# Eight pieces of normalised rows on one engine: GpSimd's three move to VectorE, and six of the eight move behind the first routing

## The chip, the cores and the metric

One core of one Trainium2 chip runs one launch of the kernel. The metric is device time in microseconds. Five engines work side by side, each with its own instruction stream, and meet only at semaphores: PE (TensorE: products and transposes), DVE (VectorE), ACT (ScalarE), POOL (GpSimd) and SP (SyncE, which here only issues DMAs).

## The reference, cut to what matters

128 rows of 32 steps of 128 features are normalised, shifted and scaled by a vector that depends on the row's subject, and sent through a mixture of 8 experts, two per token:

```python
h = (x - mu) * rsqrt(var + 1e-05) * ln_g + ln_b          # over the features
h_norm = (h - h.mean(1)) * rsqrt(h.var(1) + 1e-08)       # over the 32 steps
gamma, beta = split(style network of subj_emb[subject_ids])
h = h_norm * (softplus(gamma) + 1e-08) + beta
probs = softmax(h_flat @ router_w);  gates, idx = top_k(probs, 2), gates normed
hid  = relu(h_flat @ exp_w1[e] + exp_b1[e])              # 128 -> 512
eout = hid @ exp_w2[e] + exp_b2[e]                       # 512 -> 128
out  = x + sum over the two chosen experts of gate * eout
```

The kernel computes the experts only for the tokens that chose them.

## The kernel before, in words

**Tokens and chunks.** A partition holds one of the 128 rows, with its 32 steps side by side. `H` holds for each step the normalised row (128 values), its gate and its number. It is made in 8 pieces of 4 steps (`CHUNK`), each by two 128x512 instructions: `Z` times `co[CO_A]`, then plus `co[CO_C]` (`make_h` on VectorE, L607 to L610). Steps also come in 4 phases of 8 (`PHASE_T`): a phase is two pieces.

**Two routings.** `FIRST_PHASE = (0, 1, 4)`: the first routing covers phase 0 (pieces 0 and 1), the second one phases 1 to 3. For each chunk PE transposes the piece into PSUM (`turn_h`, L815), ACT copies it to SBUF (`turned_out`, L458) and PE forms its logits (`logits`, L821). `route(g)` on VectorE (L615 to L673) finds both experts, gates and the place of each token in its expert's list; for that it needs PE's counts (`counts`, L831) and ACT's exponentials (`exponentials`, with a table load). `list_tiles(g)` (L677) then works out which tile of 128 list rows belongs to which expert; PE turns the answer into a row (`list_turned`, L839), and `tiles_out(g)` (L705) puts it where the engines read it. Tiles known by the end of each phase: 9, 25, 41, and 71 in all (`TILES_BY`), so the last phase leaves 30.

**Who makes the pieces before.** VectorE makes pieces 0 to 4 (`H_DVE = 5`) straight after the coefficients, then routes. GpSimd makes pieces 5 to 7 at the same time (L343 to L347). PE takes the chunks in order, waiting for `h_ready` or `h_pool`; the counts of the first routing stand behind chunk 3 (`TURNED_AHEAD = 3`), and the first list's turn behind the last chunk's transposes.

**GpSimd's train.** After its pieces GpSimd sends each row of `H` into the experts' lists in device memory, with an indirect DMA for each step and choice (`send`, L352): 16 sends a phase, 64 in all. It waits for `place_ready` and `gate_ready` of the first routing before send 1, and of the second before send 17 (L367 to L371). 36 sends go first (`AHEAD`); after that every tile's result is scattered back to device memory by another indirect DMA (`give_back`, L384), and the other 28 sends are spread between the first 25 give-backs.

**The tile loop.** SP loads a phase's tiles once all its sends have landed (L274 to L281), and the last phase's also once the fill rows are there. PE turns a tile, makes two products (L876, L885); VectorE copies that expert's weights and adds the bias; ACT applies relu and the gate. PE, ACT and VectorE enter this loop when both lists of tiles are out. At the end SP reads the results back, VectorE adds them to `x`, and SP writes the output.

Of the kernel before, what the change touches and what calls it, by code (L numbers as in the profile page):

```python
# [15 lines left out]
B, T, D = 128, 32, 128  # L16
E, FF = 8, 512
SE, SH, S2 = 64, 128, 64
P = 128
# [7 lines left out]
T0 = [p * PHASE_T for p in FIRST_PHASE]  # L27
LOAD_T = 8
CHUNK = 4
NCH = T // CHUNK  # L30
# [8 lines left out]
TABLE_ROWS = ZEROS_AT + (E - 1) * P  # L39
AHEAD = 36  # L40
SPREAD = 25
H_DVE = 5
TURNED_AHEAD = 3
MEAN_PE, VAR_PE = 5, 5
NOWHERE = 1 << 20
RING = 16
# [26 lines left out]
def conditional_moe_kernel(nc, x, ids, ln_g, ln_b, subj_emb, hyp_w1, hyp_b1, hyp_w2, hyp_b2,  # L73
                           sty_w1, sty_b1, sty_w2, sty_b2, router_w, exp_w1, exp_b1, exp_w2, exp_b2, out):
    fp32, i32 = mybir.dt.float32, mybir.dt.int32
    ALU, ACT, AX = mybir.AluOpType, mybir.ActivationFunctionType, mybir.AxisListType

    ctx = ExitStack()
    with ctx:
# [3 lines left out]
        def sem(name):  # L83
            return ctx.enter_context(nc.semaphore(name))
# [6 lines left out]
        Z = sb("Z", [P, T, D])  # L91
        Q = sb("Q", [P, T, D])
        H = sb("H", [P, T, ROW])
# [29 lines left out]
        co = sb("co", [P, 10, D])  # L123
        CO_A, CO_C = 8, 9
# [63 lines left out]
            sem(n) for n in ("var_ready", "sd_ready", "rsd_ready", "z_ready", "z_act", "mean_ps"))  # L188
        zc_ready, sq_ready, var_ps, vt_ready, sdt_ready = (
            sem(n) for n in ("zc_ready", "sq_ready", "var_ps", "vt_ready", "sdt_ready"))  # L190
        norm_ready, h_ready, h_pool, hT_ps, hT_sb, logit_ps = sem("norm_ready"), sem("h_ready"), sem("h_pool"), sem("hT_ps"), sem("hT_sb"), sem("logit_ps")
        d_ready, exp_ready, runs_ready, count_ps = sem("d_ready"), sem("exp_ready"), sem("runs_ready"), sem("count_ps")
        second_ready = sem("second_ready")
        place_ready, gate_ready, fill_ready, list_ready, list_ps, tiles_ready = (
# [104 lines left out]
        def _(pool):  # L299
            steps = [0]  # L300

            def settle(ins):

                steps[0] += 1
                ins.then_inc(pool_step, 1)
                pool.wait_ge(pool_step, steps[0])
# [32 lines left out]
            settle(pool.iota(H[:, :, D + 1:D + 2].bitcast(i32), [[1, T], [0, 1]], base=0, channel_multiplier=T))  # L339


            pool.wait_ge(norm_ready, 1)
            for n in range(H_DVE, NCH):  # L343
                t = slice(4 * n, 4 * n + 4)
                over_t = lambda a: co[:, a:a + 1, :].to_broadcast([P, 4, D])
                settle(pool.tensor_tensor(H[:, t, 0:D], Z[:, t, :], over_t(CO_A), ALU.mult))  # L346
                pool.tensor_tensor(H[:, t, 0:D], H[:, t, 0:D], over_t(CO_C), ALU.add).then_inc(h_pool, 1)  # L347
            pool.wait_ge(h_pool, NCH - H_DVE)


            def send(t, k):
# [11 lines left out]
            def sends(which):  # L363
                for s in which:
                    p, r = divmod(s, TOPK * PHASE_T)
                    k, t = r // PHASE_T, p * PHASE_T + r % PHASE_T
                    if r == 0 and p in FIRST_PHASE:  # L367
                        g = FIRST_PHASE.index(p)
                        pool.wait_ge(h_ready, min(T0[g + 1] // CHUNK, H_DVE))
                        pool.wait_ge(place_ready, 2 * g + 2)  # L370
                        pool.wait_ge(gate_ready, g + 1)  # L371
                    if k == 1 and t % CHUNK == 0:
                        turn_over(t // CHUNK)
                    send(t, k)
# [30 lines left out]
        def _(act):  # L405
# [49 lines left out]
            def turned_out(chunks):  # L455
                for n in chunks:
                    act.wait_ge(hT_ps, n + 1)
                    act.activation(Q[:, 4 * n:4 * n + 4, :], pHT[n % 4].rearrange("p (t d) -> p t d", d=P), ACT.Copy).then_inc(hT_sb, 1)  # L458
# [12 lines left out]
            act.wait_ge(vt_ready, 1)  # L471
            act.wait_ge(b1_ps, 1)
            act.activation(B1[:, :], pB1, ACT.Copy).then_inc(b1_sb, 1)
            turned_out(range(TURNED_AHEAD))
            exponentials(0)
            turned_out(range(TURNED_AHEAD, NCH))
            exponentials(1)
            act.wait_ge(tiles_ready, GROUPS)
            act.wait_ge(b1_sb, 1)
# [33 lines left out]
        def _(dve):  # L513
# [163 lines left out]
            def list_tiles(g):  # L677
                known = FIRST_PHASE[g + 1]
                J = slice(0, known * E)
                pe_ = lambda ap: ap.rearrange("p (s e) -> p s e", e=E)  # L680
                full = min(known, PHASES - 1)
                if known == PHASES:

                    settle(V.scalar_tensor_tensor(fill_f[:, :], first[0:1, 0:E], 1.0, come[0:1, PHASES, :], ALU.add, ALU.add))
                    V.tensor_copy(fill_at[:, :], fill_f[:, :]).then_inc(fill_ready, 1)

                    V.tensor_scalar(whole_i[:, 0, full, :], come[:, known, :], float(P - 1), None, ALU.add)
                settle(V.tensor_copy(whole_i[:, 0, 0:full, :], come[:, 1:full + 1, :]))
                settle(V.tensor_scalar(whole_i[:, 1, 0:known, :], whole_i[:, 0, 0:known, :], P.bit_length() - 1, P.bit_length() - 1,
                                       ALU.logical_shift_right, ALU.logical_shift_left))  # L690
                settle(V.tensor_copy(whole[:, 1:known + 1, :], whole_i[:, 1, 0:known, :]))
                V.tensor_tensor(pe_(seg[:, 1, J]), whole[:, 0:known, :], pe_(first[:, J]), ALU.add)
                settle(V.tensor_tensor(pe_(seg[:, 0, J]), whole[:, 1:known + 1, :], whole[:, 0:known, :], ALU.subtract))
                settle(V.tensor_tensor_scan(seg_end[:, 1:known * E + 1], ones[:, J], seg[:, 0, J], 0.0, ALU.mult, ALU.add))
                V.tensor_scalar(jump[:, known * E:known * E + 1], seg_end[:, known * E:known * E + 1], -1.0, float(ZEROS_AT - 1), ALU.mult, ALU.add)
                V.tensor_scalar(passed[:, J], seg_end[:, 1:known * E + 1], at[:, 0:1], None, ALU.is_le)
                settle(V.tensor_tensor(jump[:, J], seg[:, 1, J], seg_end[:, J], ALU.subtract))
                V.tensor_tensor(steps_by[:, 1, J], passed[:, J], next_expert[:, J], ALU.mult)
                settle(V.tensor_tensor(seg[:, 2, J], jump[:, 1:known * E + 1], jump[:, J], ALU.subtract))
                settle(V.tensor_tensor(steps_by[:, 0, J], passed[:, J], seg[:, 2, J], ALU.mult))  # L700
                settle(V.tensor_reduce(tile_no[:, :], steps_by[:, :, J], AX.X, ALU.add))
                V.tensor_tensor(tile_no[:, 0:1], tile_no[:, 0:1], at[:, :], ALU.add).then_inc(list_ready, 1)


            def tiles_out(g):  # L705
                tiles = slice(0, TILES_BY[0]) if g == 0 else slice(TILES_BY[0], NT)
                dve.wait_ge(list_ps, g + 1)
                row, expert = pList[:, 0:NT], pList[:, NT:2 * NT]
                V.tensor_scalar(bias_of[:, tiles], expert[:, tiles], float(FC), None, ALU.mult)
                V.tensor_scalar(expert_of[:, tiles], expert[:, tiles], float(FF), None, ALU.mult)  # L710
                V.tensor_copy(row_of[:, tiles], row[:, tiles]).then_inc(tiles_ready, 1)
                dve.wait_ge(tiles_ready, g + 1)

            dve.wait_ge(consts, 1)
            for n in range(H_DVE):
                make_h(n)
            route(0)
            list_tiles(0)
            tiles_out(0)
            route(1)  # L720
            list_tiles(1)
# [40 lines left out]
            for c in range(NCH):  # L762
                t = slice(c * CHUNK, (c + 1) * CHUNK)
# [6 lines left out]
        def _(pe):  # L770
# [34 lines left out]


            def turn_h(n):
                if n < H_DVE:
                    pe.wait_ge(h_ready, n + 1)
                else:  # L810
                    pe.wait_ge(h_pool, n + 1 - H_DVE)
                if n >= 4:
                    pe.wait_ge(hT_sb, n - 3)
                for a in range(4):
                    last = nc.tensor.transpose(pHT[n % 4][:, a * P:(a + 1) * P], H[:, 4 * n + a, 0:D], ident[:, :])  # L815
                last.then_inc(hT_ps, 1)

            def logits(n):
                pe.wait_ge(hT_sb, n + 1)
                for t in range(4 * n, 4 * n + 4):  # L820
                    last = mm(pLogit[0 if t < T0[1] else 1][:, t * E:(t + 1) * E], Q[:, t, :], w_router[:, :], start=True, stop=True)  # L821
                return last
# [5 lines left out]
            def counts(g):  # L828
                J = slice(FIRST_PHASE[g] * E, FIRST_PHASE[g + 1] * E)
                pe.wait_ge(runs_ready, g + 1)  # L830
                mm(pCount[:, J], lower[:, :], cnt[:, 0, J], start=True, stop=True)  # L831
                mm(pCount[:, PHASES * E + J.start:PHASES * E + J.stop], ones[:, 0:P], cnt[:, 0, J],
                   start=True, stop=True).then_inc(count_ps, 1)
# [9 lines left out]
            for n in range(NCH):  # L843
                if n == T0[1] // CHUNK:
                    logits(n - 1).then_inc(logit_ps, 1)
                    turn_h(n)
                else:
                    turn_h(n)
                    if n >= 1:
                        logits(n - 1)  # L850
                if n == TURNED_AHEAD:
                    counts(0)
                if n == NCH - 1:
                    list_turned(0)
            logits(NCH - 1).then_inc(logit_ps, 1)
# [67 lines left out]
```

## Time and profile before

| | before |
|---|---|
| three timed runs | 272.10, 272.63, 272.82 us |
| median | 272.63 us |
| span of the profiled execution | 272.0 us (the page gives no other time for it) |
| PE busy | 186.6 us, 69% |
| DVE busy | 169.4 us, 62% |
| POOL busy | 154.6 us, 57% |
| ACT busy | 136.1 us, 50% |
| mean granted TensorE clock | 0.830 |

A busy share is a mean over stages that have different limits, so the stages have to be looked at one by one. L352 is line 352 of the kernel. Times count from the start of the span. In a timeline a row gives start, duration, engine, line, operation, output and inputs, and how many instructions of that kind were merged; in square brackets stands how long the engine was idle before it and what ended the wait ("issue": nothing that the profile shows).

### The profile page before, as it was taken

The numbers are of one execution on the slowest core, as the hardware profiler recorded it, in microseconds if no ns is written. First come the engines' busy times: TensorE is split into PE (matmuls) and PEld (weight loads), VectorE is DVE, ScalarE is ACT, GpSimd is POOL, SyncE is SP. The second block draws the span as 40 slices with busy tenths as digits, with TensorE's granted clock in tenths as the row PEclk, the third lists the DMA queues.
The fourth block names the chain that finished last, engine by engine and source line by source line (L and its number), as shares of the span: only waits on it lengthen the run. The fifth ranks groups of instructions, "written<-read, shape, count | busy, mean of one in ns | idle before, by whom it ended". The sixth has DMA issues, their size and how long they took to land.

```text
span 272.0 us, 6162 instructions
## 1 busy us (share of the span) xinstructions
PE 186.6 (69%) x1351; PEld 171.4 (63%) x1351; DVE 169.4 (62%) x528; ACT 136.1 (50%) x409; POOL 154.6 (57%) x186
## 2 busy tenths in 40 slices
PE   0085451869510896799994998978999999993000
PEld 0041221869510895799994997867999999993000
DVE  0698999983496564366672475544767676650383
ACT  1067830231100375387782686555877878783000
POOL 1500007606777777777777777777777775465000
PEclk9998586555555599799996899999999999999555
DMA  5689600000112443432323223232333231110797
GB/s 159 204 267 334 165 0 1 0 2 29 50 49 70 108 100 91 115 93 64 79 58 94 77 69 77 74 73 79 107 98 97 78 98 41 40 35 6 259 365 301
DMA packets 24361, 27.93 MB, mean 103 GB/s; under 512 B 4948, under 2 KB 16503, under 8 KB 24338
## 3 DMA queue, kind: packets, MB, share of 16 engines
q1 hardware_dynamic: 19394, 18.99, 25.0%
q0 software_dynamic: 4352, 8.50, 9.4%
q10 hardware_dynamic: 592, 0.20, 0.3%
q14 instruction: 17, 0.14, 0.2%
q8 instruction: 6, 0.10, 0.2%
HBM read 16.12 MB, written 12.01 MB: 103 GB/s over the span
## 4 chain that ended last, share of the span: by engine, by line
PE 33%; POOL 20%; DVE 19%; DMA 13%; issue 8%; SPq 3%; ACT 2%; ACTq 0%; POOLq 0%; DVEq 0%
PE ps L876 14%; PE ps L885 12%; POOL rows L352 12%; POOL results L384 7%; PE ps L821 3%; DMA Q<-results 3%; DVE H L610 2%; DMA se<-in_L_cond_subj_emb_dram,idx 2%; DVE H L609 2%; DMA idx<-in_itok_B_dram 2%; DMA tile_in<-rows 2%; DMA rows<-H,place 2%; PE ps L868 2%; DVE Q L579 2%; DMA results<-y,tile_in 2%
## 5 line engine op out<-in xcount | busy, mean ns | idle before, releaser
L501 ACT ACTIVATE hid<-ps,B 128x128 f32<-128x128 f32 x284 | 81.9, 368 | 57.7 <-PE ps L876 57.5
L384 POOL DMA_INDIRECT results<-y,tile_in x71 | 73.1, 1030 | 27.9 <-issue 16.8
L352 POOL DMA_INDIRECT rows<-H,place x64 | 64.6, 1009 | 29.3 <-issue 16.5
L876 PE MATMUL ps<-hT,w_tile 128*128 128x128 f32 x568 | 80.1, 287 | 0.0
L885 PE MATMUL ps<-w_tile,hid 128*128 128x128 f32 x568 | 77.1, 280 | 0.1
L876 PEld LDWEIGHTS ps<-hT,w_tile 128*128 128x128 f32 x568 | 73.1, 201 | 1.1 <-issue 0.2
L885 PEld LDWEIGHTS ps<-w_tile,hid 128*128 128x128 f32 x568 | 71.2, 197 | 0.3 <-issue 0.3
L731 DVE COPY w_tile<-W 128x512 f32 x71 | 33.2, 468 | 33.6 <-issue 33.6
L756 DVE TENSOR_TENSOR y<-ps,B 128x128 f32<-128x128 f32 x71 | 20.6, 290 | 20.6 <-PE ps L885 16.4
L508 ACT ACTIVATE y<-y,tile_in 128x128 f32<-128x128 f32 x71 | 28.6, 403 | 5.8 <-issue 1.2
L868 PE MATMUL ps<-ident,tile_in 128*128 128x128 f32 x71 | 20.6, 291 | 15.6 <-DMA tile_in<-rows 15.5
L732 DVE COPY w_tile<-W 128x512 f32 x71 | 30.9, 435 | 0.0
L746 DVE COPY hT<-ps 128x128 f32<-128x128 f32 x71 | 20.3, 286 | 13.5 <-PE ps L868 12.1
L346 POOL TENSOR_TENSOR H<-Z,co 128x512 f32<-128x512 f32 x3 | 5.1, 1710 | 31.8 <-DVE co L604 31.8
L868 PEld LDWEIGHTS ps<-ident,tile_in 128*128 128x128 f32 x71 | 10.5, 148 | 17.9 <-issue 17.1
L815 PE MATMUL ps<-ident,H 128*128 128x128 f32 x32 | 8.8, 430 | 9.4 <-DVE H L610 9.4
L458 ACT ACTIVATE Q<-ps 128x512 f32<-128x512 f32 x8 | 4.8, 595 | 20.4 <-PE ps L815 20.4
L821 PEld LDWEIGHTS ps<-w_router,Q 128*128 128x128 f32 x64 | 14.5, 333 | 0.2 <-issue 0.2
L821 PE MATMUL ps<-w_router,Q 128*128 128x8 f32 x64 | 13.9, 348 | 0.0
L815 PEld LDWEIGHTS ps<-ident,H 128*128 128x128 f32 x32 | 6.7, 246 | 10.3 <-issue 7.1
L766 DVE TENSOR_TENSOR Z<-Z,Q 128x512 f32<-128x512 f32 x8 | 5.5, 688 | 9.2 <-DMA Q<-results 9.2
L799 PE MATMUL ps<-Q,ident 128*128 128x512 f32 x10 | 7.2, 894 | 5.2 <-ACT Q L450 5.2
(161 smaller groups left out, 136.0 us busy)
## 6 DMA issues: line engine op xcount, KB each, us to landing
tile_in<-rows SPq DMA_DIRECT2D x71, 65.0 KB, 1.9
X<-in_x_dram SPq DMA_DIRECT2D x4, 512.0 KB, 7.5
W<-in_L_cond_exp_w_dram SPq DMA_DIRECT2D x1, 2048.0 KB, 9.6
Z<-results SPq DMA_DIRECT2D x8, 256.0 KB, 5.7
Q<-results SPq DMA_DIRECT2D x8, 256.0 KB, 5.9
out_dram<-X SPq DMA_DIRECT2D x8, 256.0 KB, 5.9
results<-y,tile_in POOLq DMA_INDIRECT x71, 2.3
rows<-H,place POOLq DMA_INDIRECT x64, 2.4
```

What stands on the lines that cost most here:

```text
L352: pool.indirect_dma_start(out=rows[:, :], out_offset=bass.IndirectOffsetOnAxis(ap=place[:, k, t:t + 1], axis=0), in_=H[:, t, :], in_offset ...
L384: pool.indirect_dma_start(out=results[:, :], out_offset=bass.IndirectOffsetOnAxis(ap=tile_in[:, k, D + 1:D + 2].bitcast(i32), axis=0), in_ ...
L501: last = act.activation(hid[:, (k - 1) % 2, c, :], pHid[(k - 1) % 2][:, c // 2, c % 2, :], ACT.Relu, bias=B1[:, bass.ds(b + c, 1)])
L508: act.activation(y[:, m, :], y[:, m, :], ACT.Copy, scale=tile_in[:, m, D:D + 1]).then_inc(y_sb, 1)
L731: V.tensor_copy(w1_tile[:, k % 4, :], W1[:, bass.ds(w, FF)])
L732: V.tensor_copy(w2_tile[:, k % 4, :], W2[:, bass.ds(w, FC * D)]).then_inc(weights_ready, 1)
L746: V.tensor_copy(hT[:, k % 2, :], pTile[k % 2]).then_inc(tile_sb, 1)
L756: V.tensor_tensor(y[:, m, :], pY[m % 2], B2[:, bass.ds(w // FC, D)], ALU.add).then_inc(y_sum, 1)
L821: last = mm(pLogit[0 if t < T0[1] else 1][:, t * E:(t + 1) * E], Q[:, t, :], w_router[:, :], start=True, stop=True)
L868: nc.tensor.transpose(pTile[k % 2], tile_in[:, k, 0:D], ident[:, :]).then_inc(tile_ps, 1)
L876: last = mm(pHid[k % 2][:, c // 2, c % 2, :], w1_tile[:, k % 4, c * P:(c + 1) * P], hT[:, k % 2, :], start=True, stop=True)
L885: last = mm(pY[k % 2], hid[:, k % 2, c, :], w2_tile[:, k % 4, c * D:(c + 1) * D], start=(c == 0), stop=(c == FC - 1))
```

## The change

VectorE makes all eight pieces: two (`H_FIRST`) ahead of the first routing, and six between the first list of tiles and its reading back. GpSimd's loop goes, and with it the semaphore `h_pool`; every consumer waits on `h_ready`. GpSimd's wait for pieces is now for 2 ahead of the first 16 sends, and for 8 ahead of the others. ACT copies two chunks instead of three out of PSUM before the first exponentials. On PE the counts of the first routing move from behind chunk 3 to behind the logits of chunk 1, ahead of chunk 2's transposes.

```diff
-H_DVE = 5
-TURNED_AHEAD = 3
+H_FIRST = 2
@@ gpsimd
-            pool.wait_ge(norm_ready, 1)
-            for n in range(H_DVE, NCH):
-                t = slice(4 * n, 4 * n + 4)
-                over_t = lambda a: co[:, a:a + 1, :].to_broadcast([P, 4, D])
-                settle(pool.tensor_tensor(H[:, t, 0:D], Z[:, t, :], over_t(CO_A), ALU.mult))
-                pool.tensor_tensor(H[:, t, 0:D], H[:, t, 0:D], over_t(CO_C), ALU.add).then_inc(h_pool, 1)
-            pool.wait_ge(h_pool, NCH - H_DVE)
...
-                        pool.wait_ge(h_ready, min(T0[g + 1] // CHUNK, H_DVE))
+                        pool.wait_ge(h_ready, T0[g + 1] // CHUNK)
@@ scalar
-            turned_out(range(TURNED_AHEAD))
+            turned_out(range(H_FIRST))
             exponentials(0)
-            turned_out(range(TURNED_AHEAD, NCH))
+            turned_out(range(H_FIRST, NCH))
@@ vector
-            for n in range(H_DVE):
+            for n in range(H_FIRST):
                 make_h(n)
             route(0)
             list_tiles(0)
+            for n in range(H_FIRST, NCH):
+                make_h(n)
             tiles_out(0)
             route(1)
@@ tensor
-                if n < H_DVE:
-                    pe.wait_ge(h_ready, n + 1)
-                else:
-                    pe.wait_ge(h_pool, n + 1 - H_DVE)
+                pe.wait_ge(h_ready, n + 1)
...
                 if n == T0[1] // CHUNK:
                     logits(n - 1).then_inc(logit_ps, 1)
+                    counts(0)
                     turn_h(n)
                 else:
                     turn_h(n)
                     if n >= 1:
                         logits(n - 1)
-                if n == TURNED_AHEAD:
-                    counts(0)
```

## Rows read from the trace of the kernel before

**Rows 1.** The page, chain that ended last: shares of the span by engine.
```profile
PE 33%; POOL 20%; DVE 19%; DMA 13%; issue 8%; SPq 3%; ACT 2%; ACTq 0%; POOLq 0%; DVEq 0%
```

**Rows 2.** Waits of POOL, 62 to 184 us: us in total, times, longest.
```profile
POOL results L384 <- ACT y L508: 1.5, 5, 0.3
```

**Rows 3.** Groups by line, POOL, 62 to 184 us: busy, mean ns, idle before, releasers.
```profile
L352 POOL DMA_INDIRECT rows<-H,place x64 | 64.6, 1009 | 29.3 <-issue 16.5 <-DVE place L673 10.3 <-POOL H L360 2.2
L384 POOL DMA_INDIRECT results<-y,tile_in x27 | 27.5, 1017 | 8.2 <-issue 6.7 <-ACT y L508 1.5
```

**Rows 4.** Timeline, POOL, 62 to 190 us.
```profile
62.70 1.06 POOL L352 DMA_INDIRECT rows<-H,place  x1 [10.28 <-DVE place L673]
...
74.73 1.16 POOL L352 DMA_INDIRECT rows<-H,place  x1 [0.30 <-issue]
...
84.17 0.96 POOL L352 DMA_INDIRECT rows<-H,place  x1 [0.30 <-issue]
...
111.10 1.00 POOL L384 DMA_INDIRECT results<-y,tile_in  x1 [0.30 <-issue]
...
181.29 0.97 POOL L352 DMA_INDIRECT rows<-H,place  x1 [0.31 <-issue]
```

**Rows 5.** Timeline, all engines, 36 to 55.5 us.
```profile
42.49 0.69 DVE L609 TENSOR_TENSOR H<-Z,co 128x512 f32<-128x512 f32 x1
42.61 1.69 POOL L346 TENSOR_TENSOR H<-Z,co 128x512 f32<-128x512 f32 x1 [31.75 <-DVE co L604]
...
46.48 1.64 DVE L610 TENSOR_TENSOR H<-H,co 128x512 f32<-128x512 f32 x1
...
53.61 0.69 DVE L609 TENSOR_TENSOR H<-Z,co 128x512 f32<-128x512 f32 x1
...
54.10 1.28 ACT L465 ACT_TABLE_LOAD   x1
54.33 0.69 DVE L610 TENSOR_TENSOR H<-H,co 128x512 f32<-128x512 f32 x1
```

**Rows 6.** Timeline, PE, 40 to 74 us.
```profile
48.17 1.11 PE L815 MATMUL ps<-ident,H 128*128 128x128 f32 x4 [2.08 <-DVE H L610]
49.08 3.42 PE L821 MATMUL ps<-w_router,Q 128*128 128x8 f32 x16
...
64.41 1.09 PE L815 MATMUL ps<-ident,H 128*128 128x128 f32 x4
...
66.87 1.09 PE L815 MATMUL ps<-ident,H 128*128 128x128 f32 x4
...
69.96 1.88 PE L821 MATMUL ps<-w_router,Q 128*128 128x8 f32 x8
```

**Rows 7.** Timeline, VectorE's rows of both routings, 54 to 83 us.
```profile
54.94 0.22 DVE L626 TENSOR_REDUCE rs<-ps 128x8 f32<-128x64 f32 x1
...
61.70 0.16 DVE L673 CAST place<-rs 128x8 int32<-128x8 f32 x1
...
64.02 0.23 DVE L702 TENSOR_TENSOR tile_no<-tile_no,at 128x1 f32<-128x1 f32 x1
...
71.94 0.36 DVE L626 TENSOR_REDUCE rs<-ps 128x24 f32<-128x192 f32 x1 [1.57 <-PE ps L821]
...
72.73 0.36 DVE L630 SCALAR_TENSOR_TENSOR rt<-rt,tie 128x192 f32<-128x192 f32 x1
...
74.68 0.36 DVE L637 TENSOR_TENSOR rt<-rt,rs 128x192 f32<-128x192 f32 x1
...
82.15 0.17 DVE L673 CAST place<-rs 128x24 int32<-128x24 f32 x1
```

**Rows 8.** Busy time of each engine in stretches, with granted PE clock, DMA share, GB/s.
```profile
60.00:65.00 5.00, 5.00 (x26) 5.00 (x25) 3.77 (x25) 1.19 (x2) 2.00 (x2) 0.50 0.05 17
...
95.00:100.00 5.00, 5.00 (x47) 5.00 (x46) 3.22 (x11) 3.73 (x13) 4.07 (x6) 1.00 0.44 101
...
182.00:246.00 64.00, 62.48 (x554) 61.80 (x553) 40.64 (x125) 50.25 (x165) 44.98 (x44) 1.00 0.27 74
```

More of the change, by code:

```diff
@@ L190, in conditional_moe_kernel @@
             sem(n) for n in ("zc_ready", "sq_ready", "var_ps", "vt_ready", "sdt_ready"))
-        norm_ready, h_ready, h_pool, hT_ps, hT_sb, logit_ps = sem("norm_ready"), sem("h_ready"), sem("h_pool"), sem("hT_ps"), sem("hT_sb"), sem("logit_ps")
+        norm_ready, h_ready, hT_ps, hT_sb, logit_ps = sem("norm_ready"), sem("h_ready"), sem("hT_ps"), sem("hT_sb"), sem("logit_ps")
         d_ready, exp_ready, runs_ready, count_ps = sem("d_ready"), sem("exp_ready"), sem("runs_ready"), sem("count_ps")
```

## The prediction

> **What bounds the kernel now.** I began with the chain of waits: its largest parts are PE (33%) and POOL (20%) [rows 1]. In order of time they are two stretches, POOL's indirect DMAs up to 183 us and PE's products after them. So I asked next who lets POOL start, and whether it ever rests once it has started.
>
> It rests nowhere. Between 62 and 184 us POOL issues 64 row sends (L352) and 27 give-backs (L384). The gap before each is 0.3 us, its own issue cost; the give-backs put down to ACT have no longer one [rows 2, 3]. The only real wait is 10.3 us before the first send, for the places of the first routing [rows 3]. From 62.70 to 182.26 POOL is a rigid train of work. Its first 16 sends are phase 0; the 17th, at 84.17, is the first that needs the second routing [rows 4]. In this run those places are out at 82.15 + 0.17 = 82.32 [rows 7]. The first send came 62.70 - 61.86 = 0.84 us after the first places (61.70 + 0.16) [rows 4, 7], so the 17th could have gone at 83.16: the second routing is 1.01 us early, no more. Behind the train PE is the bound, 62.48 us busy of 64 from 182 to 246 at full clock [rows 8], working off the 30 tiles of phase 3, whose loads wait for the last sends. So what delays the 17th send delays the end by as much, and what only brings the first send forward ends in a pause before the 17th.
>
> **The first two pieces and the first routing: 5.2 us earlier.** While POOL makes its pieces (1.69 us an instruction), VectorE's instructions of the same shape take 1.64 us; the first, begun before POOL's, and those after POOL has finished take 0.69 [rows 5]. With POOL idle all run at 0.69. Starts step by 0.72 (53.61 to 54.33) and 0.61 (54.33 to the routing at 54.94) [rows 5, 7]. Four instructions from 42.49: 43.21, 43.82, 44.54, end 45.23. Before, the second piece ended at 46.48 + 1.64 = 48.12.
>
> PE turned that piece at 48.17, 0.05 later, and ended the first 16 passes of logits at 49.08 + 3.42 = 52.50, 4.33 us on [rows 6]. Afterwards: 45.28 + 4.33 = 49.61. VectorE is then free; before, it was still making pieces 3 and 4 and began the routing at 54.94 [rows 7]. A routing that only waits for its logits begins 0.10 us after them (69.96 + 1.88 = 71.84, routing at 71.94 [rows 6, 7]), so now at 49.71: 5.23 us earlier. ACT's table load for the exponential (1.28 us at 54.10 [rows 5]) comes after its second copy, which ends near 47.1: done by 48.4, hidden under the logits. The counts product moves ahead of the third turn; the routing waits for it as before. Places are out at 61.86 - 5.23 = 56.63 and the first send goes at 57.47. The 16th, which ended 0.30 before the 17th began, at 83.87, now ends at 78.64.
>
> **The six pieces behind the first list: the second routing 4.8 us later.** The list ended at 64.02 + 0.23 = 64.25 [rows 7], so now at 59.02. Piece 2 is ready 0.72 + 0.69 = 1.41 us on, at 60.43, each further one 0.72 + 0.61 = 1.33 us later, the last at 67.1. Before, PE had turned pieces 2 and 3 and made the third chunk's logits in the time before the counts, in which it would otherwise have waited. Now pieces 2 to 7 all come behind the list. PE turns piece 2 at 60.48 and piece 3 at 61.81; from there a chunk (four transposes, eight passes of logits) takes 66.87 - 64.41 = 2.46 us [rows 6], more than VectorE's 1.33, so PE sets the pace: piece 7 is turned at 61.81 + 4 x 2.46 = 71.65. From there to the second routing it was 71.94 - 66.87 = 5.07 us (two chunks' logits and the turned list) [rows 6, 7]. Second routing: 76.72, which is 4.78 us later than 71.94.
>
> Does a send on POOL slow these twelve instructions as POOL's own arithmetic did? The trace has no 512-wide one beside a send. The lower end is 0.69, the time alone, and nothing makes it less; the upper end is 1.64 [rows 5]. I take 0.69: a product of two SBUF operands, 192 wide, took 0.36 us at 74.68 beside a send, and as much at 72.73 beside none [rows 4, 7], where POOL's arithmetic cost 2.4 times. PE's 2.46 us a chunk hides up to about 1.2 us an instruction.
>
> The Trainium skill ("SBUF — State Buffer", "Who interferes with whom") says that a VectorE instruction with two SBUF inputs and a GpSimd instruction that reads SBUF lock each other out. For POOL's arithmetic the rows agree (0.69 against 1.64); if it held for a send, which reads its places from SBUF, the sum would be rival C's, and the 0.36 speaks against it.
>
> The reverse, VectorE holding up sends, costs at most 12 x 0.69 = 8.3 us, inside the pause worked out next.
>
> **What comes late then.** Places of the second routing: 76.72 + (82.32 - 71.94) = 87.10; the 17th send 0.84 later at 87.94, against 84.17: +3.77 us. POOL's pause there is 87.94 - 78.64 = 9.3 us, 0.3 of it the usual gap: it gains 5.2 and loses 9.0. The second list of tiles, which PE, ACT and VectorE wait for ahead of the tile loop, is also 4.8 us later; but POOL's first give-back stands behind 36 sends, at 111.10 [rows 4], and has 3.8 us more now, so its tile need not be sooner. The first list's turn on PE stays behind chunk 6, so row numbers for phase 0 come about 4.8 us later, near 75; SP needs phase 0's landed sends for its loads, and the last of these is only issued at 78.6, so that hides. The fill rows behind those loads on SP are needed for phase 3 only. The six instructions that leave POOL are worth nothing by themselves: it waited 10.3 us after them [rows 3].
>
> Sum: +3.77 on a span of 272.0 is 275.8. The median of the timed runs is 0.63 above that span, so 272.63 + 3.77 = **276.4 us**.
>
> **Rivals.**
> A, the forecast: PE's six slow chunks push the second routing. 276.4.
>
> B, faster: PE's clock. Asked for six chunks in one go, PE might be granted full clock there, 2.4 instead of 1.2 GHz. A chunk at half its 2.46 us is 1.23, and the pieces (1.33) set the pace: piece 7 turned at 67.15, second routing 2.5 us later at 69.7, places at 80.1, 17th send at 80.9: -3.2 us, 269.4. It decides from a chunk of about 1.7 us down: there five chunks at 0.75 less each have eaten the 3.77. Against it: from 60 to 65 PE was busy without a gap with just this work, and the granted clock stayed at 0.50, its 1.2 GHz level, to come up only with the tile loop's products [rows 8]; now PE also rests for some 6 us before piece 2.
>
> The Trainium skill ("TensorE: Matmul & The Clock Gate", "Part 1: The HAM clock gate") says that sustained activity releases the throttle. By that the six chunks would get the faster clock and the time B's 269.4; the 0.50 of the busy stretch disagrees with it for this work.
>
> C, slower still: sends slow the six pieces as POOL's arithmetic did. Pitch 3.28, last piece at 59.02 + 6 x 3.28 = 78.7, second routing at 83.8, 17th send at 95.0: +10.9, 283.5. For it: the 1.64 [rows 5]; against: the 0.36 [rows 7].
>
> D, no change: POOL makes the pause good, because in the later train it waits for finished tiles that would now be ready in time. 272.6. Against it: no gap of the train exceeds the issue cost [rows 2, 3].
>
> That the change does not do what it says (VectorE not at 0.69 with POOL silent) is excluded by the instructions after 53.6 [rows 5]; and a first routing brought forward by less only shortens POOL's pause.
>
> **How the numbers follow.** Chances: A 0.76, B 0.07, C 0.10, D 0.07. A's own range is 275.2 to 277.6: some tenths for the handing over at each of six chunks and for POOL's uneven sends, and the spread of the runs, 272.10 to 272.82. That alone leaves out more than 2 in 10; the range reaches into the lower part of C and most of the way to D: 273.8 to 280.0. A measurement of this kernel tells about 0.3% (0.8 us) from no change. Faster: B and a sliver of D and A, 0.09; same: the rest of D, 0.07; slower: A and C, 0.84.
>
> **What would show it.** Pieces 0 and 1 in instructions of 0.69 us and the first routing near 49.7; first send near 57.5; twelve instructions of 0.69 from about 59; PE at 2.46 a chunk with clock 0.50 and the second routing near 76.7; a POOL gap of some 9 us before the 17th send, released by the second places; and from there a train that lies 3.8 us later to the end. It is wrong if the chunk takes 1.3 us (B), the instructions 1.6 (C), or if the train has made up time by its last send (before at 181.29 [rows 4]), which should start near 185.1.

## The result, and the profile after

The changed kernel takes 275.49 us (median of 275.17 to 275.70), the kernel before 272.61 beside it: 2.88 us slower, ratio 1.0104 with a 95% interval of 1.0080 to 1.0128, which is 2.2 to 3.5 us. The forecast was 276.4. Executions more than 1.5% longer than the fastest of their version (two of ten with PE kept busy, one of four with both limits pushed, both below) are left out of the medians and ranges.

VectorE after, in its timeline (start, duration, line; the bracket is the idle time before and what ended it):

```profile
40.85 0.69 DVE L601 TENSOR_TENSOR H<-Z,co 128x512 f32<-128x512 f32 x1
...
42.90 0.69 DVE L602 TENSOR_TENSOR H<-H,co 128x512 f32<-128x512 f32 x1
...
48.02 0.23 DVE L618 TENSOR_REDUCE rs<-ps 128x8 f32<-128x64 f32 x1 [4.42 <-PE ps L812]
...
54.78 0.16 DVE L665 CAST place<-rs 128x8 int32<-128x8 f32 x1
...
57.02 0.16 DVE L694 TENSOR_TENSOR tile_no<-tile_no,at 128x1 f32<-128x1 f32 x1
57.10 0.73 DVE L601 TENSOR_TENSOR H<-Z,co 128x512 f32<-128x512 f32 x1
57.87 0.69 DVE L602 TENSOR_TENSOR H<-H,co 128x512 f32<-128x512 f32 x1
...
64.52 0.69 DVE L602 TENSOR_TENSOR H<-H,co 128x512 f32<-128x512 f32 x1
...
74.86 0.36 DVE L618 TENSOR_REDUCE rs<-ps 128x24 f32<-128x192 f32 x1 [1.57 <-PE ps L812]
...
77.60 0.36 DVE L629 TENSOR_TENSOR rt<-rt,rs 128x192 f32<-128x192 f32 x1
...
85.06 0.17 DVE L665 CAST place<-rs 128x24 int32<-128x24 f32 x1
```

This execution's clock starts differently from that of [rows 5], where the first piece began at 42.49. So I count from the start of the first piece. The first routing begins 7.17 us after it (before: 54.94 - 42.49 = 12.45 [rows 5, 7]), 5.28 sooner. The second begins after 34.01 us (before: 29.45), 4.56 later. All pieces run at 0.68 to 0.73 us an instruction, the six beside the sends too.

PE after, timeline, and below it the busy times from 62 to 74 us (PE, PEld, DVE, ACT, POOL, then the granted clock):

```profile
58.62 1.11 PE L806 MATMUL ps<-ident,H 128*128 128x128 f32 x4 [5.88 <-DVE H L602]
...
67.33 1.09 PE L806 MATMUL ps<-ident,H 128*128 128x128 f32 x4
...
69.79 1.09 PE L806 MATMUL ps<-ident,H 128*128 128x128 f32 x4
```
```profile
62.00:74.00 12.00, 12.00 (x61) 11.73 (x61) 3.44 (x8) 2.39 (x4) 9.30 (x14) 0.50 0.16 51
```

PE waits 5.88 us for piece 2 and 0.21 us for piece 3, then works without a pause at 0.50, a chunk every 69.79 - 67.33 = 2.46 us, as in [rows 6]. And POOL, timeline:

```profile
55.79 1.02 POOL L344 DMA_INDIRECT rows<-H,place  x1 [46.39 <-DVE place L665]
...
75.89 0.96 POOL L344 DMA_INDIRECT rows<-H,place  x1 [0.31 <-issue]
86.00 0.96 POOL L344 DMA_INDIRECT rows<-H,place  x1 [9.14 <-DVE place L665]
...
182.36 0.97 POOL L344 DMA_INDIRECT rows<-H,place  x1 [0.31 <-issue]
```

The first send goes at 14.94 us after the first piece (before 20.21 [rows 4, 5]), and ahead of the 17th POOL now pauses 9.14 us for the places of the second routing. Behind it the train has no gap again:

```profile
POOL results L376 <- ACT y L500: 1.8, 6, 0.3
```

(POOL's waits, as in [rows 2]: us in total, times, longest.)

### The profile page after: what moved, and what is told of

It reads as the page before. It is cut to its first block, busy times and chain, and to the rows that moved or that the text cites. A ratio compares the mean times of both kernels' runs of the same rounds, so it can differ in the third digit from the quotient of the medians.

```text
span 273.2 us, 6161 instructions
## 1 busy us (share of the span) xinstructions
PE 184.0 (67%) x1351; PEld 169.1 (62%) x1351; DVE 167.0 (61%) x534; ACT 136.0 (50%) x409; POOL 143.5 (53%) x180
## 4 chain that ended last, share of the span: by engine, by line
PE 40%; DVE 20%; POOL 15%; DMA 11%; issue 7%; ACT 2%; SPq 1%; ACTq 0%; POOLq 0%; DVEq 0%
PE ps L866 16%; PE ps L875 15%; POOL rows L344 10%; POOL results L376 5%; PE ps L812 5%; DMA se<-in_L_cond_subj_emb_dram,idx 2%; PE ps L806 2%; PE ps L858 2%; DMA tile_in<-rows 2%; DMA Q<-results 2%; DVE Q L571 2%; DVE Z L760 2%; DMA rows<-H,place 2%; DMA idx<-in_itok_B_dram 2%; DMA results<-y,tile_in 2%
## 5 line engine op out<-in xcount | busy, mean ns | idle before, releaser
L344 POOL DMA_INDIRECT rows<-H,place x64 | 64.4, 1006 | 74.2 <-DVE place L665 55.5
L376 POOL DMA_INDIRECT results<-y,tile_in x71 | 72.1, 1016 | 28.8 <-issue 17.0
L866 PE MATMUL ps<-hT,w_tile 128*128 128x128 f32 x568 | 78.8, 283 | 1.7 <-DVE hT L740 1.7
L866 PEld LDWEIGHTS ps<-hT,w_tile 128*128 128x128 f32 x568 | 71.4, 197 | 3.1 <-DVE w_tile L726 2.0
L527 DVE BATCH_NORM_STATS2 stats<-X 128x6 f32<-128x128 f32 x32 | 6.6, 278 | 5.0 <-DMA X<-in_x_dram 5.0
L793 PE MATMUL ps<-Q,ident 128*128 128x512 f32 x10 | 6.0, 759 | 5.2 <-ACT Q L442 5.2
```

Source lines behind the costliest of these rows:

```text
L344: pool.indirect_dma_start(out=rows[:, :], out_offset=bass.IndirectOffsetOnAxis(ap=place[:, k, t:t + 1], axis=0), in_=H[:, t, :], in_offset ...
L376: pool.indirect_dma_start(out=results[:, :], out_offset=bass.IndirectOffsetOnAxis(ap=tile_in[:, k, D + 1:D + 2].bitcast(i32), axis=0), in_ ...
L866: last = mm(pHid[k % 2][:, c // 2, c % 2, :], w1_tile[:, k % 4, c * P:(c + 1) * P], hT[:, k % 2, :], start=True, stop=True)
```

## The experiments

Theory A: the 17th send sets the end, and what sets that is the later of two things, the 16 sends ahead of it and the places of the second routing; in the changed kernel the places, because six chunks at 2.46 us come behind the first list. Rival R: VectorE's pieces beside the sends are the price, wherever they stand. Rival F: the first send alone sets the train.

**Six pieces ahead of the list.**
```diff
             route(0)
-            list_tiles(0)
             for n in range(H_FIRST, NCH):
                 make_h(n)
+            list_tiles(0)
```


> The changed kernel with the six pieces straight behind the first routing's places, ahead of the list of tiles instead of behind it. Theory A (the end follows the 17th send, and that follows the places of the second routing, which six chunks at PE's 2.45 us put off): the pieces begin 2.2 us sooner, so do the second routing and the 17th send: 275.5 - 2.2 = 273.3 us. Rival R (six pieces on VectorE beside the sends are the price, wherever they stand): no gain, 275.5 us.

Measured 272.52 us against 272.69 (ratio 1.0004, 0.9982 to 1.0025), 0.8 below A's figure. POOL's timeline has the 17th send at 42.85 us from the first piece (40.87), 2.3 sooner than in the changed kernel:

```profile
83.72 0.95 POOL L344 DMA_INDIRECT rows<-H,place  x1 [6.63 <-DVE place L665]
```

The pieces stand beside the sends here too, and the loss is gone, where R expected 275.5. R falls.

**Five pieces first.**
```diff
-H_FIRST = 2
+H_FIRST = 5
+TURNED_AHEAD = 3
...
-            turned_out(range(H_FIRST))
+            turned_out(range(TURNED_AHEAD))
             exponentials(0)
-            turned_out(range(H_FIRST, NCH))
+            turned_out(range(TURNED_AHEAD, NCH))
...
             route(0)
-            list_tiles(0)
             for n in range(H_FIRST, NCH):
                 make_h(n)
+            list_tiles(0)
...
                     logits(n - 1).then_inc(logit_ps, 1)
-                    counts(0)
...
+                if n == TURNED_AHEAD:
+                    counts(0)
```


> VectorE still makes all eight pieces, but five ahead of the first routing, in the 4.4 us in which it waits for its logits anyway, and three straight behind the places; PE takes the counts behind chunk 3 as before the change. Theory A: pieces 0 and 1, the first routing and the first send stay as in the changed kernel; chunks 2 to 4 are turned while the routing runs, piece 5 is turned near 56.4 on the changed kernel's clock, the second routing begins near 66.4 instead of 74.9, the 17th send goes some 8.4 us sooner, with hardly a pause of POOL left: 275.5 - 8.4 = 267.0 us. Rival F (the first send sets the train): no gain over the changed kernel, since the first send is where it was: 275.5 us. Rival R: 275.5 too.

Measured 267.60 us against 272.69 (ratio 0.9826, 0.9793 to 0.9858). Rows of its timelines (VectorE, PE, POOL):

```profile
47.12 0.69 DVE L603 TENSOR_TENSOR H<-H,co 128x512 f32<-128x512 f32 x1
48.24 0.23 DVE L619 TENSOR_REDUCE rs<-ps 128x8 f32<-128x64 f32 x1 [0.43 <-PE ps L813]
...
56.00 1.37 POOL L345 DMA_INDIRECT rows<-H,place  x1 [46.54 <-DVE place L666]
...
56.54 1.12 PE L807 MATMUL ps<-ident,H 128*128 128x128 f32 x4 [1.13 <-DVE H L603]
...
66.54 0.36 DVE L619 TENSOR_REDUCE rs<-ps 128x24 f32<-128x192 f32 x1 [1.57 <-PE ps L813]
...
77.92 0.95 POOL L345 DMA_INDIRECT rows<-H,place  x1 [0.30 <-issue]
```

Three more pieces fill VectorE's wait for the logits (4.42 us in the changed kernel, 0.43 here) and cost the first routing nothing: it begins 7.17 us after the first piece (41.07) in both. Piece 5 is turned at 56.54 (expected 56.4), the second routing begins at 66.54 (66.4), and POOL has no pause left. The first send is where the changed kernel has it, 14.93 us after the first piece, and the kernel is still 8 us faster, so F falls, and R with it. Among the versions with steady times this one is the fastest, ahead of both kernels.

**The first send held back.**
```diff
-                        pool.wait_ge(h_ready, T0[g + 1] // CHUNK)
+                        pool.wait_ge(h_ready, 5 if g == 0 else NCH)
```


> The changed kernel, with GpSimd's first send held back until VectorE has made piece 4, about 7.5 us later. Theory A: the first 16 sends fit into the pause of 9.1 us all the same, the 17th send stays where it is: 275.5 us, within 0.5. Rival F (the first send sets the train): 275.5 + 7.5 = 283.0 us.

Measured 274.80 us against 272.69 (ratio 1.0071, 1.0044 to 1.0098; that overlaps the changed kernel's interval, but 274.80 is 0.7 below A's 275.5, just outside its 0.5). POOL's timeline:

```profile
61.85 1.21 POOL L344 DMA_INDIRECT rows<-H,place  x1 [52.35 <-DVE H L602]
...
86.35 0.96 POOL L344 DMA_INDIRECT rows<-H,place  x1 [3.40 <-DVE place L665]
```

The first send is 20.60 us behind the first piece (41.25) instead of 14.94: held back by 5.7 us, not 7.5, since I had placed piece 4 too late. The pause shrinks from 9.14 to 3.40 and the 17th send stays (45.10 against 45.15). With the 5.7 us, F would have given 281.2. In the changed kernel the earlier first send is worth nothing.

**The order alone, GpSimd keeping its three pieces.**
```diff
@@ against the kernel before
-            for n in range(H_DVE):
+            for n in range(H_FIRST):
                 make_h(n)
             route(0)
             list_tiles(0)
+            for n in range(H_FIRST, H_DVE):
+                make_h(n)
```
(`H_FIRST = 2`; ACT and the place of `counts(0)` as in the changed kernel.)

> The order of the change alone: GpSimd still makes pieces 5 to 7, VectorE makes 0 and 1 ahead of the first routing and 2 to 4 behind the first list; PE's counts as in the changed kernel. Theory A: pieces 0 and 1 take 1.64 us an instruction, the first routing starts 2.3 us earlier than before the change instead of 5.2, and all six chunks 2 to 7 still come behind the list: second routing 7.7 us later than before, 17th send 6.6 us later, 272.6 + 6.6 = 279.2 us. Rival R (the price is VectorE's extra three pieces beside the sends): less than the changed kernel, 272.6 to 274.5 us.

Measured 279.13 us against 272.69 (ratio 1.0244, 1.0214 to 1.0275), as A expected and beyond R's 274.5. VectorE's and POOL's timelines:

```profile
41.79 1.63 DVE L610 TENSOR_TENSOR H<-H,co 128x512 f32<-128x512 f32 x1
...
51.11 0.23 DVE L626 TENSOR_REDUCE rs<-ps 128x8 f32<-128x64 f32 x1 [4.42 <-PE ps L823]
...
78.05 0.36 DVE L626 TENSOR_REDUCE rs<-ps 128x24 f32<-128x192 f32 x1 [1.57 <-PE ps L823]
...
89.19 0.96 POOL L352 DMA_INDIRECT rows<-H,place  x1 [9.17 <-DVE place L673]
```

The change is two things with opposite signs. Moving six chunks behind the list costs 6.4 us; relieving GpSimd, by which VectorE's first pieces take 0.69 instead of 1.63, gives some 3 of it back (51.11 - 41.06 = 10.05 to the first routing here, 7.17 in the changed kernel).

**The kernel before, once more.**

> The kernel before, unchanged, profiled once more. In the profile of before, the first DMA landed 5.92 us after its issue against 4.46 in the changed kernel, VectorE's first piece began at 42.49 against 40.85, and the train from the 17th to the last send took 97.1 us against 96.4. If these differences belong to single executions, this profile has a first piece near 41, a span near 270.6, and a train between 95 and 97.5; if they belong to the kernel, 42.5, 272 and 97.1.

Its span is 269.9 us (0.7 below the 270.6 expected), its time 271.70. POOL's and VectorE's timelines:

```profile
41.06 0.69 DVE L609 TENSOR_TENSOR H<-Z,co 128x512 f32<-128x512 f32 x1
...
82.75 0.97 POOL L352 DMA_INDIRECT rows<-H,place  x1 [0.30 <-issue]
...
179.36 0.97 POOL L352 DMA_INDIRECT rows<-H,place  x1 [0.30 <-issue]
```

The intervals up to the 17th send repeat to 0.01 us: 41.69 from the first piece, as in [rows 4, 5] (84.17 - 42.49 = 41.68). The late start belonged to that one execution; the train took 96.61 us here, 97.12 there and 96.36 in the changed kernel.

**PE kept busy ahead of the six chunks.**
```diff
                     counts(0)
+                    for d in range(5):
+                        mm(pVar, ident[:, :], Z[:, 0:4, :].rearrange("p t d -> p (t d)"), start=True, stop=True)
                     turn_h(n)
```


> The changed kernel, with five extra 512-wide products on PE (their result is used nowhere) between the counts and the turn of chunk 2, in the 5.8 us in which PE waits. Theory A (the six chunks are slow because PE works at half clock): if the granted clock comes up for them, a chunk takes 1.3 us instead of 2.45 as long as it lasts, each such chunk brings the second routing and the 17th send 1.1 us forward, two to six of them: 275.5 - 2.2 to 275.5 - 6.7, that is 268.8 to 273.3 us, and the pause of POOL shortens by as much. If the clock stays at 0.50 there, 275.5 to 275.9 us and nothing learnt. Rival R (VectorE's pieces beside the sends are the price): 275.5 whatever the clock.

Measured 269.17 us (267.98 to 271.99) against 272.26 (ratio 0.9896, 0.9855 to 0.9937). Busy times with the granted clock, and PE's and POOL's timelines:

```profile
56.00:58.00 2.00, 2.00 (x3) 0.67 (x2) 1.83 (x10) 0.00 (x0) 1.70 (x2) 0.50 0.10 33
58.00:60.00 2.00, 2.00 (x5) 0.86 (x4) 1.93 (x5) 0.00 (x0) 1.39 (x3) 0.87 0.10 33
...
64.00:66.00 2.00, 2.00 (x22) 2.00 (x21) 1.35 (x3) 1.15 (x2) 1.70 (x2) 1.00 0.20 67
```
```profile
52.78 7.39 PE L839 MATMUL ps<-Z,ident 128*128 128x512 f32 x10
...
63.49 0.63 PE L806 MATMUL ps<-ident,H 128*128 128x128 f32 x4
...
64.78 0.64 PE L806 MATMUL ps<-ident,H 128*128 128x128 f32 x4
```
```profile
80.06 0.95 POOL L344 DMA_INDIRECT rows<-H,place  x1 [2.95 <-DVE place L665]
```

After the 512-wide products the clock is at 1.00, a chunk takes 64.78 - 63.49 = 1.29 us instead of 2.46, and the 17th send comes 39.01 us after the first piece (41.05) instead of 45.15. The products ran until about 60, longer than the wait, so chunk 2 was turned 1.2 us later than in the changed kernel (60.01 - 41.05 = 18.96 against 58.62 - 40.85 = 17.77); the faster chunks more than made that good. Products whose result nobody uses make the kernel 6 us faster than the changed one. The pieces on VectorE are the same as in the changed kernel: R falls again, and A's second half, PE's half clock, is shown by its removal.

**All eight pieces first.**
```diff
-            for n in range(H_FIRST):
+            for n in range(NCH):
                 make_h(n)
             route(0)
             list_tiles(0)
-            for n in range(H_FIRST, NCH):
-                make_h(n)
```
(`counts(0)` behind chunk 4, five chunks turned out ahead of the first exponentials.)

> VectorE makes all eight pieces ahead of the first routing, PE takes the counts behind chunk 4. Theory A: now the first routing waits for VectorE (till near 51.5 on the changed kernel's clock instead of 48.0), the first send starts 3.5 us later than in the changed kernel, near 59.3, the second routing starts near 66 and is never waited for; the 17th send follows the 16th without a pause, near 81.2 against 86.0: 275.5 - 4.8 = 270.7 us, 3.2 above the version with five pieces first. Rival (the second routing alone sets the end, the first send never): as the version with five first or better, 267.6 us.

Measured 269.78 us against 272.26 (ratio 0.9897, 0.9849 to 0.9945). POOL's timeline; the second places were out at 76.58 + 0.17:

```profile
59.56 1.02 POOL L344 DMA_INDIRECT rows<-H,place  x1 [50.19 <-DVE place L665]
...
80.77 0.95 POOL L344 DMA_INDIRECT rows<-H,place  x1 [0.30 <-issue]
```

This is the other limit: the places wait 4 us for POOL, and the first send decides. F is right where the second places are early. The kernel before stands there too, by the 1.01 us of the prediction, and so does the version with five pieces first: its second places were out at 76.95, so its 17th send could have gone 0.84 later, at 77.79, and went at 77.92.

**Both limits pushed at once.** Pieces ahead of the list, and the extra products (`keep_busy`) in all three of PE's waits: 8 ahead of the first turn, then 3 and 4.
```diff
+            keep_busy(8)
...
+                    keep_busy(3)
                     counts(0)
+                    keep_busy(4)
                     turn_h(n)
...
-                if n == NCH - 1:
-                    list_turned(0)
             logits(NCH - 1).then_inc(logit_ps, 1)
+            list_turned(0)
```


> The changed kernel with the six pieces ahead of the list, and with extra 512-wide products on PE (results used nowhere) in each of its waits: 8 before the first turn, 3 before the counts, 4 before chunk 2; the first list is turned behind the last logits. Theory A with PE at full clock: the logits of the first two chunks end 2.2 us sooner, so do the first routing and the first send (near 53.6 on the changed kernel's clock); VectorE, and no longer PE, then sets the second routing, near 64.0, with its places near 74.5; the 17th send comes near 75.5, at once behind the 16th, 10.5 us sooner than in the changed kernel: 275.5 - 10.5 = 265.0 us, about 2.5 below the version with five pieces first. If the clock falls again in between, up to 267.5. Rival R (the price is VectorE's pieces beside the sends): 273 or more.

Measured 266.00 us (264.53 to 267.81) against 272.95 (ratio 0.9716, 0.9675 to 0.9757). Its busy times, and POOL's timeline:

```profile
55.00:60.00 5.00, 4.33 (x40) 4.09 (x38) 4.86 (x9) 2.39 (x4) 3.78 (x5) 1.00 0.12 40
60.00:65.00 5.00, 5.00 (x27) 5.00 (x27) 3.21 (x16) 1.19 (x2) 4.03 (x6) 0.52 0.16 53
```
```profile
78.81 0.96 POOL L344 DMA_INDIRECT rows<-H,place  x1 [3.39 <-DVE place L665]
```

The first send came 12.97 us after the first piece (54.13 - 41.16), 2 sooner than in the changed kernel, but in the profiled execution the clock fell back after 60 us, while PE was on the chunks' own work, and POOL paused 3.39 us again before the 17th send, which came 37.65 us after the first piece; the expectation had 34.65 (75.5 - 40.85). Only the fastest run, 264.53, reached the 265.0; the median is within the 267.5 expected with a falling clock.

All profiles side by side. The 17th send counts from the start of the first piece; its shift, and the time of the profiled execution itself, are against the second profile of the kernel before (41.69 and 271.70 us); the median is against the runs of the kernel before beside it:

| kernel | 17th send | shift | profiled execution | median |
|---|---|---|---|---|
| before, once more | 41.69 | | | |
| changed | 45.15 | +3.46 | +3.47 | +2.88 |
| pieces ahead of the list | 42.85 | +1.16 | +0.45 | -0.17 |
| five first | 36.85 | -4.84 | -4.43 | -5.09 |
| first send held back | 45.10 | +3.41 | +3.91 | +2.11 |
| order alone | 48.13 | +6.44 | +5.94 | +6.44 |
| PE kept busy | 39.01 | -2.68 | -2.12 | -3.09 |
| all first | 39.61 | -2.08 | -1.37 | -2.48 |
| both limits | 37.65 | -4.04 | -3.89 | -6.95 |

The 17th send tells the time of the execution in which it was seen to 0.7 us. It tells the median to 1.3 us, but for the last row, whose profiled execution (267.81) was 1.8 above its median. In all ten profiles the train from the 17th to the last send takes 95.9 to 97.1 us, and from the end of the last send to the end of the span it is 89.0 to 90.2 us, so what sets the versions apart by more than about 1 us lies ahead of the 17th send.

## Why the prediction was right

- **The first routing.** Pieces 0 and 1 run at 0.69 us with POOL silent, and the first routing comes 5.28 us sooner, where 5.23 were forecast.
- **Six pieces undisturbed by the sends.** They take 0.68 or 0.69 us beside them, but for one instruction of 0.73, as taken from the 192-wide row of [rows 7]; C falls. The row at 72.73, read as the one beside no send, ran beside a small copy on POOL (`72.81 0.32 POOL L360 COPY H<-gate 128x4 f32<-128x4 f32 x1`). The changed kernel has the clean one: the product of 74.68 stands there at 77.60, in POOL's pause, and takes 0.36 us too. The Trainium skill's rule ("SBUF — State Buffer", "Who interferes with whom") holds for GpSimd's arithmetic (1.63 again in the order alone), and these rows disagree with carrying it over to sends. The reverse is small: sends beside the six pieces take 1.02 us instead of 0.97.
- **A chunk of 2.46 us at half clock, the second routing 4.78 us later.** The chunk takes 2.46 us at 0.50; the second routing is 4.56 us later. The 0.22 too much is for the most part at the list's end: I began piece 2 when the last list instruction ended (0.23 after its start), but VectorE starts the next instruction 0.08 us after it (57.02 to 57.10), as it already did between some of the list's own; the rest is some hundredths here and there.
- **The 17th send 3.77 us later, after a pause of 9.3.** It is 3.47 us later, after 9.14. Beside the 0.22 it was the delay from places to send, 86.00 - 85.23 = 0.77 us instead of 0.84.
- **The rigid train hands the delay through.** The gaps after the 17th send are at most 0.3 us, those ahead of give-backs too, so neither D nor the later second list of tiles sets the end. The profiled execution is 3.47 us above the second profile of the kernel before. The medians differ by 2.88; the 0.6 between the two is not traced, and both lie within the interval of the ratio.
- **B** had a real price, but its condition was not met: the chunks' own work did not bring the clock up, as the 12.00 busy us at 0.50 show. With 512-wide products ahead of them the clock did come up, and then the chunk took 1.29 us, near B's 1.23.
- **What lies around the span.** I read the median as 0.63 us above the span of 272.0. In the other executions of the kernel before, time less span is 1.8 to 2.9 us (271.70 - 269.9 = 1.8 in its second profile). The execution shown was slower than the median, so the 0.63 mixes two executions. The forecast of 276.4 did not hang on it: it is the median plus 3.77.

## What to carry to other kernels

When one engine runs a train of work without gaps, look for the item in it that waits for the latest result; bringing the train's start forward only moves the gap, until the start itself becomes the limit. Work put on a waiting engine is free while it fits the wait: the changed kernel left VectorE idle for 4.42 us ahead of its first routing and put six pieces behind the list, three of which would have fitted there. Price a moved step by the slowest engine that it feeds: six pieces of 1.33 us cost PE 2.46 each.

## What the runs showed of the hardware that I had not expected

Extra 512-wide products on PE can pay: granted clock 1.00 instead of 0.50 in the chunks that followed, and about 6 us of time. It is not steady: times spread over at least 4.0 us (267.98 to 271.99) with them, against 2.3 for thirteen runs of the kernel before beside them and 0.5 for four of the changed kernel, and in the last experiment the clock fell back in the middle of the chunks. That the clock makes the spread is not shown, since one execution of each version was profiled. The start is not steady either: the first small DMA landed 5.92 us after its issue in the profile of before and 4.46 in the one after; the first piece began at 42.49 in the former, 1.64 us later than in the latter. In the second profile of the kernel before it landed after 4.42 us.

The first entry of the chain of waits (start, duration), before and after:

```profile
0.81 5.92 DMA idx<-in_itok_B_dram
```
```profile
0.81 4.46 DMA idx<-in_itok_B_dram
```

Not tried: five pieces first together with a busy PE, which would push both limits from the best steady version.
